# A block quantizer on VectorE: fused threshold sums in two halves with semaphores, one product on GpSimd

### Which function is being tuned?

```python
_GRID = [0.0, 0.5, 1.0, 1.5, 2.0, 3.0, 4.0, 6.0]
_MID = [0.25, 0.75, 1.25, 1.75, 2.5, 3.5, 5.0]

def fp4_quant_dequant(x):            # blocks of 16 along the last dim
    xb = x.reshape(shape[:-1] + (shape[-1] // BLOCK, BLOCK))
    scale = jnp.max(jnp.abs(xb), axis=-1, keepdims=True) / 6.0
    scale = jnp.maximum(scale, jnp.float32(1e-12))
    xn = xb / scale
    idx = jnp.searchsorted(_MID, jnp.abs(xn))
    q = _GRID[idx] * jnp.sign(xn) * scale
    return q.reshape(shape)

def fp4_linear(x, w):
    return jnp.einsum('bsk,nk->bsn', fp4_quant_dequant(x), fp4_quant_dequant(w))

gate = fp4_linear(x, w_gate)         # x: 65536 tokens x 1024; w: 2816 x 1024
y = fp4_linear(x, w_up)
h = jax.nn.silu(gate) * y
return fp4_linear(h, w_down)
```

### What does the change do?

The quantizer on VectorE is written anew. The scale comes from a reciprocal of the maximum itself, and its two forms are written directly in the type in which they are used. Thresholds 2 to 4 and 6 are compared and added in one scalar_tensor_tensor each instead of a compare and an addition, and two more of these add up the weighted counts. Every step is split into two halves of the columns, and each instruction waits by semaphore for the instruction that it needs, in place of drains. The product of sign and half scale is made by GpSimd. ScalarE's Abs and Sign, and what calls the quantizer, stay as they are, but for one more wait for GpSimd.

```diff
-        nc.vector.tensor_mul(q["aa"][:, 0:n], q["absx"][:, 0:n], bc(rcp_src))
-        nc.vector.tensor_mul(q["ss"][:, 0:n], q["sg"][:, 0:n], bc(sclh_src))
-        nc.vector.drain()
-        cb = q["c"]
-        for k in range(4):
-            nc.vector.tensor_scalar(cb[k][:, 0:n], q["aa"][:, 0:n], QTHR[k], QWTS[k],
-                                    ALU.is_gt, ALU.mult)
-        nc.vector.drain()
-        nc.vector.tensor_add(q["s1"][:, 0:n], cb[0][:, 0:n], cb[1][:, 0:n])
-        nc.vector.tensor_add(q["s2"][:, 0:n], cb[2][:, 0:n], cb[3][:, 0:n])
-        nc.vector.drain()
...
+        hn, hb = n // 2, nb // 2
+        CS = [slice(0, hn), slice(hn, n)]
+        GS = [slice(0, hb), slice(hb, nb)]
...
+            for i in (0, 1):
+                vw(mk[("mx", i)])
+                vop("rc", i, nc.vector.reciprocal(q["scl"][:, GS[i]],
+                                                  q["amax"][:, GS[i]]))
+            for i in (0, 1):
+                vw(mk[("rc", i)])
+                vop("r6", i, nc.vector.tensor_scalar(
+                    q["rcp16"][:, GS[i]], q["scl"][:, GS[i]], 6.0, 1e12,
+                    ALU.mult, ALU.min))
+                vop("sh", i, nc.vector.tensor_scalar(
+                    q["sclh16"][:, GS[i]], q["amax"][:, GS[i]], 1.0 / 12.0,
+                    5e-13, ALU.mult, ALU.max))
+            for i in (0, 1):
+                vw(mk[("r6", i)])
+                vop("aa", i, nc.vector.tensor_mul(
+                    q["aa"][:, CS[i]], q["absx"][:, CS[i]],
+                    q["rcp16"][:, GS[i]].unsqueeze(2)
+                    .broadcast_to([128, hb, 16])))
+            for i in (0, 1):
+                vw(mk[("aa", i)])
+                vop("t0", i, nc.vector.tensor_scalar(
+                    q["s1"][:, CS[i]], q["aa"][:, CS[i]], QTHR[0], 1.0,
+                    ALU.is_gt, ALU.mult))
+            for k in (1, 2, 3):
+                for i in (0, 1):
+                    vw(mk[(f"t{k-1}", i)])
+                    vop(f"t{k}", i, nc.vector.scalar_tensor_tensor(
+                        q["s1"][:, CS[i]], q["aa"][:, CS[i]], QTHR[k],
+                        q["s1"][:, CS[i]], ALU.is_gt, ALU.add))
...
+            for i in (0, 1):
+                vw(mk[("t3", i)])
+                vw(mk[("u1", i)])
+                vop("v1", i, nc.vector.scalar_tensor_tensor(
+                    q["s1"][:, CS[i]], q["s2"][:, CS[i]], 2.0,
+                    q["s1"][:, CS[i]], ALU.mult, ALU.add))
...
+            for i in (0, 1):
+                vw(mk[("v2", i)])
+                nc.vector.wait_ge(sems["gp"], gp_ss[i])
+                vop("ds", i, nc.vector.tensor_mul(
+                    dst[:, CS[i]], q["s1"][:, CS[i]], q["ss"][:, CS[i]]))
+
+        @block.gpsimd
+        def _(gpsimd):
+            w(gpsimd, "ac", AC)
+            if q.get("prev") is not None:
+                w(gpsimd, "ve", q["prev"])
+            for i in (0, 1):
+                gpsimd.wait_ge(sems["ve"], mk[("sh", i)])
+                ii = nc.gpsimd.tensor_mul(
+                    q["ss"][:, CS[i]], q["sg"][:, CS[i]],
+                    q["sclh16"][:, GS[i]].unsqueeze(2)
+                    .broadcast_to([128, hb, 16]))
+                inc(ii, "gp")
```

More of the change, by code:

```diff
@@ L220, in _ @@
         gpsimd.wait_ge(sems["po"], cnt["po"])
[L222 to L226, removed]
-        nc.vector.drain()
-        nc.vector.tensor_scalar(q["scl"][:, 0:nb], q["amax"][:, 0:nb], 1.0 / 6.0,
-                                1e-12, ALU.mult, ALU.max)
-        nc.vector.drain()
-        nc.vector.reciprocal(q["rcp"][:, 0:nb], q["scl"][:, 0:nb])
-        nc.vector.tensor_scalar_mul(q["sclh"][:, 0:nb], q["scl"][:, 0:nb], 0.5)
-        nc.vector.drain()
[L234 to L241, removed]
-        nc.vector.tensor_mul(q["aa"][:, 0:n], q["absx"][:, 0:n], bc(rcp_src))
-        nc.vector.tensor_mul(q["ss"][:, 0:n], q["sg"][:, 0:n], bc(sclh_src))
-        nc.vector.drain()
-        cb = q["c"]
-        for k in range(4):
-            nc.vector.tensor_scalar(cb[k][:, 0:n], q["aa"][:, 0:n], QTHR[k], QWTS[k],
-                                    ALU.is_gt, ALU.mult)
-        nc.vector.drain()
-        nc.vector.tensor_add(q["s1"][:, 0:n], cb[0][:, 0:n], cb[1][:, 0:n])
-        nc.vector.tensor_add(q["s2"][:, 0:n], cb[2][:, 0:n], cb[3][:, 0:n])
[L252 to L265, removed]
@@ L272, in quant_scratch @@
             "amax": sb(f"{tag}_amax", [128, nb]), "scl": sb(f"{tag}_scl", [128, nb]),
-            "sclh": sb(f"{tag}_sclh", [128, nb]), "rcp": sb(f"{tag}_rcp", [128, nb]),
             "absx": sb(f"{tag}_absx", [128, n], ddt),
@@ L276, in quant_scratch @@
             "aa": sb(f"{tag}_aa", [128, n], ddt),
-            "c": [sb(f"{tag}_c{k}", [128, n], F16 if f16 else BF16) for k in range(4)],
             "s1": sb(f"{tag}_s1", [128, n], F16 if f16 else BF16),
             "s2": sb(f"{tag}_s2", [128, n], F16 if f16 else BF16),
+            "cc": sb(f"{tag}_cc", [128, n], F16 if f16 else BF16),
             "ss": sb(f"{tag}_ss", [128, n], F16 if f16 else BF16),
-        }
-        if f16:
-            d["rcp16"] = sb(f"{tag}_rcp16", [128, nb], F16)
-            d["sclh16"] = sb(f"{tag}_sclh16", [128, nb], F16)
+            "rcp16": sb(f"{tag}_rcp16", [128, nb], F16 if f16 else F32),
+            "sclh16": sb(f"{tag}_sclh16", [128, nb], F16 if f16 else F32),
+        }
         return d
     def emit_quant_full(src, dst, n, q, first_wait=None):
+        nb = n // 16
+        assert n % 32 == 0
+        hn, hb = n // 2, nb // 2
+        CS = [slice(0, hn), slice(hn, n)]
+        GS = [slice(0, hb), slice(hb, nb)]
         @block.scalar
@@ L293, in _ @@
                 w(scalar, "ve", q["prev"])
+                w(scalar, "gp", q["prev_gp"])
             else:
                 w(scalar, "ve")
+                w(scalar, "gp")
             nc.scalar.activation(q["absx"][:, 0:n], src, AF.Abs)
@@ L298, in _, with vw, vop @@
             inc(i, "ac")
+        AC = cnt["ac"]
+        gp_ss = [cnt["gp"] + 1, cnt["gp"] + 2]
+        mk = {}
         @block.vector
         def _(vector):
-            w(vector, "ac")
-            i = emit_quant_v(src, dst, n, q)
-            inc(i, "ve")
+            def vw(v):
+                if v:
+                    nc.vector.wait_ge(sems["ve"], v)
+            def vop(key, i, instr):
+                inc(instr, "ve")
+                mk[(key, i)] = cnt["ve"]
+            nc.vector.wait_ge(sems["ac"], AC)
+            if q.get("prev") is not None:
+                vw(q["prev"])
+            for i in (0, 1):
+                vop("mx", i, nc.vector.reduce_max(
+                    q["amax"][:, GS[i]],
+                    src[:, CS[i]].rearrange("p (a b) -> p a b", b=16),
+                    axis=AX.X, apply_absolute_value=True))
+            for i in (0, 1):
[28 more added lines that the diff above has]
+            for i in (0, 1):
+                vop("u0", i, nc.vector.tensor_scalar(
+                    q["s2"][:, CS[i]], q["aa"][:, CS[i]], QTHR[4], 1.0,
+                    ALU.is_gt, ALU.mult))
+            for i in (0, 1):
+                vw(mk[("u0", i)])
+                vop("u1", i, nc.vector.scalar_tensor_tensor(
+                    q["s2"][:, CS[i]], q["aa"][:, CS[i]], QTHR[5],
+                    q["s2"][:, CS[i]], ALU.is_gt, ALU.add))
+                vop("cc", i, nc.vector.tensor_scalar(
+                    q["cc"][:, CS[i]], q["aa"][:, CS[i]], QTHR[6], 1.0,
+                    ALU.is_gt, ALU.mult))
+            for i in (0, 1):
+                vw(mk[("t3", i)])
[3 more added lines that the diff above has]
+                    q["s1"][:, CS[i]], ALU.mult, ALU.add))
+            for i in (0, 1):
+                vw(mk[("v1", i)])
+                vw(mk[("cc", i)])
+                vop("v2", i, nc.vector.scalar_tensor_tensor(
+                    q["s1"][:, CS[i]], q["cc"][:, CS[i]], 4.0,
+                    q["s1"][:, CS[i]], ALU.mult, ALU.add))
+            for i in (0, 1):
+                vw(mk[("v2", i)])
+                nc.vector.wait_ge(sems["gp"], gp_ss[i])
+                vop("ds", i, nc.vector.tensor_mul(
+                    dst[:, CS[i]], q["s1"][:, CS[i]], q["ss"][:, CS[i]]))
@@ new lines, in _ @@
+        @block.gpsimd
+        def _(gpsimd):
+            w(gpsimd, "ac", AC)
+            if q.get("prev") is not None:
+                w(gpsimd, "ve", q["prev"])
+            for i in (0, 1):
+                gpsimd.wait_ge(sems["ve"], mk[("sh", i)])
[4 more added lines that the diff above has]
+                inc(ii, "gp")
+        assert cnt["gp"] == gp_ss[1]
@@ L304, in emit_quant_full @@
         q["prev"] = cnt["ve"]
+        q["prev_gp"] = cnt["gp"]
         return cnt["ve"]
```

### What does the profiler show before the change?

How to read it: one execution, slowest core, us unless ns; L and a number is a source line. 1 busy time by engine, 2 the same in 40 slices (tenths; PEclk the granted TensorE clock), 3 DMA queues, 4 the chain that set the end, 5 groups by cost and what they waited for, 6 DMA issues and landing times.

```text
span 14766.1 us, 117788 instructions; the slowest of 8 cores (14680.2 to 14766.1 us)
## 1 busy us (share of the span) xinstructions
PE 6576.5 (45%) x27434; PEld 2718.3 (18%) x27434; DVE 7800.8 (53%) x24182; ACT 2361.9 (16%) x3996; POOL 582.6 (4%) x968
## 2 busy tenths in 40 slices
PE   1454344443555555555554003444444444441377
PEld 1111111111222222222221001111111111110133
DVE  5444554444443443443444877767767677677501
ACT  1111111112222222222222111111111111111000
POOL 1000000000000000010000000000000000000000
PEclk8766667766556555556556556767677676765688
DMA  2110101101001001001001000000000000000133
GB/s 60 40 41 34 35 34 41 41 33 52 25 28 45 25 28 45 25 28 45 25 28 39 26 24 13 22 11 11 22 11 11 22 11 11 22 8 32 68 133 115
DMA packets 285023, 505.53 MB, mean 34 GB/s; under 512 B 35506, under 2 KB 207410, under 8 KB 282306
## 3 DMA queue, kind: packets, MB, share of 16 engines
q1 hardware_dynamic: 235842, 333.82, 7.2%
q0 software_dynamic: 48512, 164.18, 3.0%
HBM read 294.17 MB, written 199.81 MB: 33 GB/s over the span
## 4 chain that ended last, share of the span: by engine, by line
DVE 37%; PE 23%; DMA 11%; issue 11%; DVEq 8%; ACT 6%; SPq 2%; ACTq 0%; POOL 0%; POOLq 0%
DMA s_siluz<-stg_ev 4%; PE p_d L1538 3%; DVE q_c L247 3%; DMA s_xbc<-stg_ev 3%; DVEq L244 3%; DVE q_aa L242 2%; DVE q_amax L224 2%; PE ptrA L324 2%; DVE q_c L254 2%; PE p_sc L1312 2%; DVE hb L1437 2%; PE pmm L620 2%; ACT q_sg L297 2%; PE p_seg L1312 2%; DVE q_s L259 2%
## 5 line engine op out<-in xcount | busy, mean ns | idle before, releaser
L1417 PE MATMUL p_u<-wut,xq 128*128 128x512 bf16 (+1 forms) x3072 | 1036.7, 505 | 1395.1 <-DVE hb L1437 1395.1
L620 PE MATMUL pmm<-xhT,wnt 128*128 128x512 bf16 (+1 forms) x4352 | 1164.7, 416 | 149.5 <-ACT stg_ev L637 147.9
L1408 PE MATMUL p_g<-wgt,xq 128*128 128x512 bf16 (+1 forms) x3072 | 796.7, 409 | 1.2 <-DVE wut L333 1.2
L666 DVE COPY dtstg<-pmm 16x512 f32<-16x512 f32 x16 | 10.9, 678 | 1472.3 <-PE pmm L625 1472.3
L324 PE MATMUL ptrA<-identb,wbf 128*128 128x128 bf16 (+1 forms) x408 | 59.3, 298 | 1561.4 <-DVE wbf L265 1392.7
L1538 PE MATMUL p_d<-wdt,hqt 128*128 128x512 bf16 x2816 | 642.6, 393 | 226.4 <-DVE ostg L1552 225.5
L1417 PEld LDWEIGHTS p_u<-wut,xq 128*128 128x128 bf16 x3072 | 364.7, 124 | 1970.2 <-issue 1832.8
L1129 DVE SCALAR_TENSOR_TENSOR attb<-eb,ldtT,scoresM 128x256 bf16<-128x256 bf16 x1024 | 455.1, 485 | 500.6 <-ACT eb L1115 403.1
L296 ACT ACTIVATE q_absx<-hb 128x512 f16<-128x512 f32 (+1 forms) x384 | 228.8, 596 | 2912.6 <-DVE hb L1437 2912.6
L324 PE MATMUL ptrA<-identb,qd 128*128 128x128 bf16 x512 | 74.9, 301 | 1174.0 <-DVE qd L265 1174.0
L324 PE MATMUL ptrA<-identb,hqb 128*128 128x128 bf16 x768 | 112.1, 299 | 1036.8 <-DVE hqb L265 986.3
(11 more groups left out here) (219 smaller groups left out, 13234.7 us busy)
## 6 DMA issues: line engine op xcount, KB each, us to landing
s_hqT<-hqTb POOLq DMA_DIRECT2D x16, 2816.0 KB, 11.5
hqt<-s_hqT SPq DMA_DIRECT2D x16, 2816.0 KB
xbcw<-s_xbc SPq DMA_DIRECT2D x272, 128.8 KB
s_xbc<-stg_ev SPq DMA_DIRECT2D x272, 128.0 KB
ubuf<-u SPq DMA_DIRECT2D x16, 2048.0 KB
s_siluz<-stg_ev POOLq DMA_DIRECT2D x256, 128.0 KB, 2.0
zld<-s_siluz SPq DMA_DIRECT2D x16, 2048.0 KB
ubp<-u SPq DMA_DIRECT2D x64, 512.0 KB
```

The lines of the kernel that those rows point to most:

```text
L620: nc.tensor.matmul(pm[0:rows, :], wnt[:, k * F + ft * 128: k * F + ft * 128 + rows], xhT[:, k * TILE:(k + 1) * TILE], start=(k == 0), stop ...
L1408: i = nc.tensor.matmul(p_g[:, 0:nn], xqb[:, k * TILE + mt * 128: k * TILE + (mt + 1) * 128], wgt[:, k * FFI + i0: k * FFI + i1], start=(k ...
L1417: i = nc.tensor.matmul(p_u[:, 0:nn], xqb[:, k * TILE + mt * 128: k * TILE + (mt + 1) * 128], wut[:, k * FFI + i0: k * FFI + i1], start=(k ...
```

### How fast was the old version?

| | us |
|---|---|
| time before, median of 2 runs (14737.15 to 14801.72) | 14769.44 |
| the profiled execution's own time | 14767.65 |
| its span, slowest core | 14766.1 |
| VectorE busy in the span | 7800.8 (53%) |
| TensorE matmuls busy | 6576.5 (45%) |
| ScalarE busy | 2361.9 (16%) |
| GpSimd busy | 582.6 (4%) |
| 9600 to 13500 us (phase 3): VectorE busy | 2736.27 of 3900 |
| the same stretch: matmuls busy | 1670.96 of 3900 |

### What did the forecast say?

VectorE was taken to set the pace, with the quantizer on the path: 0.55 us saved in each of 648 calls, nearly all on the path, gives 356 us; 14769 - 356 + 97 for waits = about 14510 us, range 14220 to 15000.

### Did it help?

Change in run time: +0.67%.

The changed kernel takes 14865.95 us (median; 14818.33 to 14949.21, 12 runs) where the kernel before, run beside it, takes 14779.96 us (11 runs): a ratio of 1.0067, 95% interval 1.0046 to 1.0089. It is 0.7% slower, where 14510 us was forecast.

The account below looks back on a forecast made before the run.

Parts of the forecast that it names:

- VectorE sets the pace: Gate/up stage: TensorE waits for hb, so all 8.11 us of the quantizer on VectorE lie on the path.
- The sum of the new instructions: Quantizer on VectorE, per call: full-rate halves 5.4 us, thresholds 0.85, last product 0.4, small ones 0.9; about 7.55 us.
- the 485 of the fused instruction in the scan stage: Fused operation, no fast form: 485 ns for 256 columns, plain full-rate product 426; sixteen full-rate halves counted at 0.34 us.
- The product costs VectorE nothing once it runs on GpSimd: Quantizer: the 7.55 us sum has no term for VectorE being held up by GpSimd's two products.
- the strongest way to the other side: GpSimd's two products, 613 ns each, hold up VectorE: 1.22 us lost per call, near 15200 us; slower by over 2%: 0.21.
- Waits give back 0.15 us a call: Quantizer: waits the other half doesn't hide, mostly around small operations and thresholds, cost 0.15 us per call, 97 us.

### Why was the prediction wrong?

The main cause: GpSimd's product of sign and half scale, taken off VectorE, holds VectorE up while it runs. With the product made only once and reused, everything else unchanged, the kernel fell from 1.0067 to 0.9743 of the time before: the holds cost about 480 us, where the rewrite without the product saves about 380.

- **VectorE sets the pace, and what the quantizer loses or gains is the kernel's loss or gain: right.** In the stage of the hidden values 0.85 us per wide call (a slice of 512 columns), taken away by reusing the product, shortened the stage from 4417.3 to 4134.9 us, 0.74 us for each of its 384 calls (64 of them are narrow, of 256 columns).
- **The sum of the new instructions, 7.55 us for a wide call instead of 8.11: right to 0.1 us.** Without the product it measured 7.45 us. The fused instruction of compare and add takes 419 ns for 256 columns, like aa, the plain product of the absolute value and the reciprocal of the scale (418), and not the 485 of the fused instruction in the scan stage, between which and 426 the forecast had to choose; no run separates what makes the 485. But the sum leaves out the product, which is 0.68 us of the work before. With the product put back on VectorE the kernel took 0.9995 of the time before (0.9978 to 1.0011): halves, semaphores and fused thresholds, with the two waits that came along, together gained nothing clear of noise, and nearly all that there was to gain was the product.
- **The product costs VectorE nothing once it runs on GpSimd: this is the step that failed.** The forecast knew the hold only as the strongest way to the other side, at 1.22 us a call and 15200 us, and left it out of the sum. It measured 0.85 us a call (8.30 us from the block maximum, with which the quantizer begins, to hb, the product that starts the next slice, against 7.45 without the product). So moving 0.68 us of work to an engine that was 96% idle was worse than leaving it. The price of 1.22 us was too high, since it took the whole recorded time of both products as hold: in the scan of the kernel before, a square of 0.61 us cost VectorE 0.40 us (1.28 against 0.88, shown below), and twice that is 0.80.
- **Waits give back 0.15 us a call, around the small operations: near in size (0.11 to 0.12 us), wrong in place.** Between the halves there is almost none. ScalarE waits for GpSimd beside what it waited for before, and VectorE for its own last call: hb to the maximum grew from 2.09 to 2.20 us, and with both waits dropped it was 2.09 again and the kernel 1.0021 of the time before.

The measured 14866 us lies inside the stated range of 14220 to 15000 us, on the other side of the time before. That is no merit of the forecast: what it left out, 0.85 us a call, happens to come near to what the rewrite saves.

Together, for the wide call shown, in the stage of the hidden values: 8.11 - 7.45 = 0.66 saved, 0.85 lost to the holds, 0.11 to waits: 0.30 us more, as the 10.50 us from hb to hb show against 10.20. Over all 320 wide calls of the slowest core the mean grew by less, from 10.35 to 10.57 us, because 128 of them took some 8.46 us from the maximum to the next hb in the kernel before, and not 8.11.

The trace of the changed kernel shows what is held: the second half of aa (two tensors, 0.84 us where its first half, begun before GpSimd, took 0.42), and the first half of the first threshold, which reads one tensor in a fast form (0.63 us where 0.22 is usual, ending within 0.1 us of GpSimd's second product). With the product moved beside the fused instructions, these were held in their place, 2.93 us for six instead of 2.10, and the kernel's time stayed (1.0068). The Trainium skill, page "SBUF — State Buffer", section "SBUF: two separate sides", says that VectorE and GpSimd share a pair of SBUF ports as an exclusive lock: a GpSimd instruction, or a VectorE one in a two-port mode or with two SBUF inputs (the latter only against a GpSimd instruction that reads SBUF, as here), has it for its whole length if it starts first, and the other waits. The trace agrees for the two-tensor instructions and for the fast threshold, with the 0.84 and 0.63 us above; that the threshold runs in such a two-port mode no run shows.

The trace of the kernel before had the hold, too, in the scan stage, and a mean hid it. Timeline of the kernel before, the decay product beside GpSimd's square:

```profile
7100.45 0.88 DVE L1129 SCALAR_TENSOR_TENSOR attb<-eb,ldtT,scoresM 128x256 bf16<-128x256 bf16 x2 [1.54 <-PE p_rep L1187]
...
7102.37 0.61 POOL L1230 TENSOR_TENSOR g2scr<-xbcw 128x256 bf16<-128x256 bf16 x1 [2.63 <-DVE xbcw L1216]
7102.37 1.28 DVE L1129 SCALAR_TENSOR_TENSOR attb<-eb,ldtT,scoresM 128x256 bf16<-128x256 bf16 x2 [0.21 <-DVE xbcw L1216]
```

Two of them take 0.88 us alone and 1.28 us when they start together with GpSimd's instruction. Over its 1024 instructions the median is 482 ns and the mean 485, which don't show it, since only 7 took more than 600 ns; the longest, 886 ns, would have.

What stays open: the two dropped waits shortened the stage of the hidden values by 64.4 us. From hb to the maximum each call got 0.12 us shorter, the narrow ones too (1.51 to 1.39 us), which makes 45 us of it. The rest, some 19 us, lies between a maximum and the next hb, most of it on the slowest cores behind the narrow calls that end a row; why is not shown. Nor does any run separate what the halves give from what the fused thresholds cost.

### What carries over to other kernels?

Before giving a part of VectorE's element-wise work to an idle GpSimd, look for a place in the trace where the two already run side by side and compare that instruction's time there with its time alone (its maximum, not its mean): here 0.68 us moved away came back as 0.85 us of holding. Splitting a chain of dependent VectorE steps into two halves with semaphores, with the thresholds fused, did not pay by itself here: 8.11 us before, 7.45 with the product left out, and with that product on VectorE, 0.68 us, the saving is used up again. When a rewrite both changes steps and moves one away, price the two apart. Drop waits that another wait implies; here two satisfied ones cost 0.11 to 0.12 us on every call.

### What did the runs show of the hardware that had not been expected?

- A product of 128x256 on GpSimd holds VectorE for three kinds of instructions of 256 columns that ran beside it here: a product with a broadcast operand (615 ns mean against 418), a threshold in its fast form (407 against 223), a fused one with two tensors (546 against 419). In the calls shown, the held two-tensor ones end 0.28 to 0.29 us after the product, and the first threshold within 0.1 us of it.
- A satisfied wait for one more semaphore was not free where its engine had been idle for another: ScalarE begins 0.89 us after the start of hb instead of 0.83, VectorE 0.17 us after the end of Sign instead of 0.11, and both went back when the waits were dropped (0.84 and 0.11). On VectorE in mid-stream no such cost showed: in the kernel before hb, with two waits already met, follows 0.34 us after the start of the instruction before it.
- GpSimd's product of 128x256 with a broadcast operand took 0.71 us beside fused instructions (1.42 for two) and a mean of 0.81 beside aa and the first threshold, against 0.61 for the plain square of the scan. The shortest of its 896 took 0.61 as well, which suggests that the longer records hold time in which VectorE's earlier instruction still ran; no run shows that by itself.
